# Relative-position tables built for two head groups at once, deeper q buffers, and context products issued whole

## What was changed

Tables are built in every second step for two groups: 24 fills, each of 8 products of 64 (or 56) moving columns, at every second sub-step from 14 on. `dt` and `qpk` have four buffers, `kpk` keeps three with loads and semaphores of its own. The loop over steps is unrolled by 12, not by 6. `values` issues a quad's products whole at one sub-step. `vraw` shares its memory with `rb`, and `relvs` with `ctxs`. Before the first step the tables of groups 0 and 1 are both made ahead of the row scores.

```diff
-XF = CH // (HB * NB)
+UNIT = 2
+XF = CH // (UNIT * HB * NB)
-JOIN_AT, INVERT_AT, SCALE_AT = 3, 8, 6
-TABLE_AT = {19 + f * 43 // DF: f for f in range(DF)}
-FIRST_TABLE_AT = {1 + f * (NT - 2) // DF: f for f in range(DF)}
+JOIN_AT, INVERT_AT, SCALE_AT, VALUES_AT = 3, 10, 7, 1
+TABLE_AT = {14 + f * 48 // DF: f for f in range(DF)}
+Q_BUFS, K_BUFS = 4, 3
...
-            def table(f, b3):
-                q = qpk[0:ROWS, b3].rearrange("r (h j a) -> r a h j", h=HB, a=P)
+            def table(f, b4):
+                q = qpk[0:ROWS, b4:b4 + UNIT].rearrange("r s (h j a) -> r a (s h) j", h=HB, a=P)
...
-            def values(q, half, b2):
+            def values(q, b2):
                 jb, c = QUADS[q]
-                begin, end = c * CH + half * CH // 2, c * CH + (half + 1) * CH // 2
-                for far, lo, hi in pieces(jb, c):
-                    lo, hi = max(lo, begin), min(hi, end)
-                    for h in range(HB if lo < hi else 0):
+                spans = pieces(jb, c)
+                for n, (far, lo, hi) in enumerate(spans):
+                    for h in range(HB):
                         mm = pe.matmul(ctxT[32 * h:32 * h + DK + 1, lo:hi], vs[:, b2, jb, :, far * HB + h],
                                        prob[:, q % RING * HB + h, lo - c * CH:hi - c * CH],
-                                       start=(FIRST[q] and half == 0), stop=False, skip_group_check=True)
-                if half == 1:
-                    mm.then_inc(pv_ok, 1)
-                elif WIN[q]:
-                    mm.then_inc(pv_begun, 1)
+                                       start=(FIRST[q] and n == 0), stop=False, skip_group_check=True)
+                        if n == h == 0 and WIN[q]:
+                            mm.then_inc(pv_begun, 1)
+                mm.then_inc(pv_ok, 1)
...
-                    if t % HB == 2 and t > HB:
+                    if t % HB == 3 and t > HB:
...
-                        values(t // HB - 1, 0, b2)
-                    if t % HB == 0 and t > HB:
-                        values(t // HB - 2, 1, b2)
+                        values(t // HB - 1, b2)
...
-                    if t in TABLE_AT and left >= 2:
-                        table(TABLE_AT[t], (i + 2) % 3)
+                    if t in TABLE_AT and tables:
+                        table(TABLE_AT[t], (i + UNIT) % Q_BUFS)
```

More of the change, by code:

```diff
@@ L651, in _ @@
         def _(pool):
-            for b in range(3):
+            for b in range(K_BUFS):
                 pool.memset(w["kpk"][ROWS:C_ROWS, b], 1.0).then_inc(pool_step, 1)
@@ L695, in attend @@
         vs = sb("vs", [P, 2, NB, DK + 1, 2 * HB])
-        vraw = sb("vraw", [P, NB, DK * HB])
-        dt = sb("dt", [P, 3, HB, NB, XW])
+        rb = sb("rb", [P, S])
+        vraw = rb[:, 0:NB * DK * HB].rearrange("p (j c) -> p j c", j=NB)
+        dt = sb("dt", [P, Q_BUFS, HB, NB, XW])
         top = dt[:].bitcast(BF16).rearrange("p b h j (x o) -> p b h j x o", o=2)[:, :, :, :, :, 1]
@@ L704, in attend @@
         ctxs = sb("ctxs", [P, S])
-        relvs = sb("relvs", [P, R, HB, NB])
+        relvs = ctxs[:].rearrange("p (a h i) -> p a h i", h=HB, i=NB)
         rs = sb("rs", [P, HB * S // P])
         rr = sb("rr", [P, HB * S // P])
-        rb = sb("rb", [P, S])
         pp = ctx.enter_context(nc.psum_tensor("pp", [P, 8 * CH], F32))
@@ L712, in attend @@
         S_BANKS, ST_BANKS, RELV_BANK, SPARE = (2, 3), (6, 4, 5), 4, 7
-        qk_in = [sem(f"qk_in{i}") for i in range(3)]
+        q_in, k_in = [sem(f"q_in{i}") for i in range(Q_BUFS)], [sem(f"k_in{i}") for i in range(K_BUFS)]
         v_in, vraw_free = sem("v_in"), sem("vraw_free")
@@ L731, in attend, with load_q, load_k @@
         blk = ctx.enter_context(nc.Block())
[L732 to L741, removed]
+        def load_q(sp, g, b4):
+            for n, part in enumerate(Q_PARTS):
+                sp.dma_start(qpk[n * DK:(n + 1) * DK, b4], dr["q"][part, bass.ds(g * DK, DK)]).then_inc(q_in[b4], 16)
+            sp.dma_start(qpk[ROWS:C_ROWS, b4], dr["c"][:, bass.ds(g * HB, HB)].rearrange("r h t -> r (h t)")).then_inc(q_in[b4], 16)
+        def load_k(sp, g, b3):
+            for n, part in enumerate(K_PARTS):
+                sp.dma_start(kpk[n * DK:(n + 1) * DK, b3], dr["k"][part, bass.ds(g * DK, DK)]).then_inc(k_in[b3], 16)
         def load_v(sp, g):
@@ L745, in load_v, with send_m @@
             sp.sem_inc(vraw_free, -1)
-            sp.dma_start(vraw[:], dr["v"][:, :, bass.ds(g * DK * HB, DK * HB)].rearrange("j p c -> p j c")).then_inc(v_in, 16)
-        def send_m(sp, b3):
+            sp.dma_start(vraw, dr["v"][:, :, bass.ds(g * DK * HB, DK * HB)].rearrange("j p c -> p j c")).then_inc(v_in, 16)
+        def send_m(sp, b4):
             sp.wait_ge(m_ok, 1)
@@ L751, in send_m, with with_tables @@
             for n, m in enumerate((m1, m2)):
-                sp.dma_start(qpk[ROWS + n:ROWS + n + 1, b3], m[:]).then_inc(m_in, 16)
+                sp.dma_start(qpk[ROWS + n:ROWS + n + 1, b4], m[:]).then_inc(m_in, 16)
         def run_steps(eng, step):
-            step(0, 0, True, 3)
-            n = (ngroups - 4) // 6 * 6
+            step(0, 0, True, 4)
+            n = (ngroups - 5) // 12 * 12
             if n:
-                with eng.Fori(0, n // 6) as turn:
-                    for k in range(1, 7):
-                        step(turn * 6 + k, k % 6, False, 3)
+                with eng.Fori(0, n // 12) as turn:
+                    for k in range(1, 13):
+                        step(turn * 12 + k, k % 12, False, 4)
             for g in range(n + 1, ngroups):
-                step(g, g % 6, False, min(3, ngroups - 1 - g))
+                step(g, g % 12, False, min(4, ngroups - 1 - g))
+        def with_tables(i, left):
+            return i % UNIT == 0 and left > UNIT
         @blk.sync
         def _(sp):
-            for g in range(3):
-                load_qk(sp, g, g)
+            for g in range(UNIT):
+                load_q(sp, g, g)
+            load_k(sp, 0, 0)
+            for g in range(UNIT, Q_BUFS):
+                load_q(sp, g, g)
+            for g in range(1, K_BUFS):
+                load_k(sp, g, g)
             sp.sem_inc(vraw_free, 1)
@@ L784, in finish @@
                 sp.sem_inc(recip_out, -16)
+                sp.wait_ge(vraw_free, 1)
                 for h in range(HB):
@@ L799, in step @@
                 if left >= 1:
-                    send_m(sp, (i + 1) % 3)
+                    send_m(sp, (i + 1) % Q_BUFS)
                 if left >= 2:
@@ L803, in step @@
                     sp.sem_inc(bufs_free, -1)
+                    if left >= 4:
+                        load_q(sp, g + 4, i % Q_BUFS)
+                    load_v(sp, g + 2)
                     if left >= 3:
-                        load_qk(sp, g + 3, i % 3)
-                    load_v(sp, g + 2)
+                        load_k(sp, g + 3, i % K_BUFS)
             run_steps(sp, step)
@@ L814, in _ @@
         def _(pe):
-            def table(f, b3):
-                q = qpk[0:ROWS, b3].rearrange("r (h j a) -> r a h j", h=HB, a=P)
+            def table(f, b4):
+                q = qpk[0:ROWS, b4:b4 + UNIT].rearrange("r s (h j a) -> r a (s h) j", h=HB, a=P)
                 if f == 0:
-                    pe.wait_ge(qk_in[b3], 16 * N_QK)
-                    pe.sem_inc(qk_in[b3], -16 * N_QK)
+                    for b in range(b4, b4 + UNIT):
+                        pe.wait_ge(q_in[b], 16 * (len(Q_PARTS) + 1))
+                        pe.sem_inc(q_in[b], -16 * (len(Q_PARTS) + 1))
                 else:
                     pe.wait_ge(dt_ok, f)
-                out = bank(SPARE).rearrange("p (x h j) -> p x h j", h=HB, j=NB)
+                out = bank(SPARE).rearrange("p (x h j) -> p x h j", h=UNIT * HB, j=NB)
                 for k in range(XF):
@@ L835, in table, with score_rows @@
                 mm.then_inc(d_full, 1)
-            def score_rows(t, b3):
+            def score_rows(t, b4, b3):
+                if t == 0:
+                    pe.wait_ge(k_in[b3], 16 * len(K_PARTS))
+                    pe.sem_inc(k_in[b3], -16 * len(K_PARTS))
                 h, ib, c = t // (NB * NC), t // NC % NB, t % NC
@@ L846, in score_rows @@
                     if lo < hi:
-                        mms.append((out[:, lo - c * CH:hi - c * CH], qpk[0:rows, b3, at:at + P],
+                        mms.append((out[:, lo - c * CH:hi - c * CH], qpk[0:rows, b4, at:at + P],
                                     kpk[0:rows, b3, h * S + lo:h * S + hi]))
@@ L850, in score_rows @@
                     o = ib % 4 * P
-                    mms.append((out[:, o:o + P], top[:, b3, h, ib, R:R + P], w["identb"][:]))
+                    mms.append((out[:, o:o + P], top[:, b4, h, ib, R:R + P], w["identb"][:]))
                 if ib and (ib - 1) // 4 == c:
                     o = (ib - 1) % 4 * P + P - R
-                    mms.append((out[0:R, o:o + R], top[:, b3, h, ib - 1, R + P:XW], w["identb"][:, P - R:P]))
```

(92 more changed lines are left out.)

## What the kernel has to compute

```python
Q, K, V = ((x @ W.T).reshape(B, S, H, dk) for W in (Wq, Wk, Wv))      # B 16, S 1024, H 16, dk 16
rel_idx = jnp.clip(pos[None, :] - pos[:, None], -32, 32) + 32
scores = jnp.einsum('bihd,bjhd->bhij', Q, K) * inv_sqrt_dk
scores = scores + jnp.einsum('bihd,ijd->bhij', Q, rel_k_emb[rel_idx]) * inv_sqrt_dk
attn = softmax(scores)
ctx = jnp.einsum('bhij,bjhd->bihd', attn, V) + jnp.einsum('bhij,ijd->bihd', attn, rel_v_emb[rel_idx])
```

## The kernel as it stood

| what | value |
|---|---|
| median of 3 runs | 6957.75 us |
| the profiled execution: time, span | 6944.32 us, 6942.6 us |
| TensorE matmul busy | 6326.4 us (91%) |
| TensorE weight load busy | 3563.4 us (51%) |
| VectorE busy | 4325.9 us (62%) |
| ScalarE busy | 3359.9 us (48%) |
| GpSimd busy | 1242.2 us (18%) |
| granted TensorE clock, mean | 0.951 of full |
| steps in the stretch 2000 to 5000 us (runs of L1081) | 36 |

### Profiler output for the unedited kernel

How to read it: one execution, slowest core, us unless ns; L and a number is a source line. 1 busy time by engine, 2 the same in 40 slices (tenths; PEclk the granted TensorE clock), 3 DMA queues, 4 the chain that set the end, 5 groups by cost and what they waited for, 6 DMA issues and landing times. The chain is left out here.

```text
span 6942.6 us, 188828 instructions
## 1 busy us (share of the span) xinstructions
PE 6326.4 (91%) x80204; PEld 3563.4 (51%) x80204; DVE 4325.9 (62%) x9393; ACT 3359.9 (48%) x5811; POOL 1242.2 (18%) x1295
## 2 busy tenths in 40 slices
PE   5876899999999999999999999999999999949887
PEld 2443455555555555555555555555555555435554
DVE  4554566666666666666666666666666666558885
ACT  2333355555555555555555555555555555512222
POOL 2333011111111111111111111111111111113433
PEclk8888799999999999999999999999999999979998
DMA  3444222222122122222222222222222222034443
GB/s 99 149 144 140 31 37 35 34 35 33 34 33 33 34 33 35 38 38 37 34 34 34 34 33 33 34 33 37 36 38 34 37 33 35 13 100 132 139 131 100
DMA packets 285287, 379.87 MB, mean 55 GB/s; under 512 B 135198, under 2 KB 220416, under 8 KB 271620
## 3 DMA queue, kind: packets, MB, share of 16 engines
q1 hardware_dynamic: 272132, 342.40, 23.2%
q0 software_dynamic: 12288, 25.21, 1.5%
HBM read 244.04 MB, written 129.62 MB: 54 GB/s over the span
## 5 line engine op out<-in xcount | busy, mean ns | idle before, releaser
L1075 DVE TENSOR_REDUCE tmax<-pp 128x1 f32<-128x512 f32 x4096 | 2769.9, 687 | 966.8 <-PE pp L859 937.5
L1041 ACT ACTIVATE prob<-pp 128x512 f32<-128x512 f32 x4096 | 2387.6, 597 | 1059.2 <-DVE pp L1111 852.0
L869 PE MATMUL pp<-qpk,kpk 98*128 98x512 bf16 (+7 forms) x5632 | 1621.0, 333 | 50.0 <-PEq L947 49.2
L859 PE MATMUL pp<-kpk,qpk 96*128 96x512 bf16 (+7 forms) x5632 | 1606.6, 330 | 12.6 <-DVE tmax L1075 7.2
L1111 DVE TENSOR_TENSOR pp<-pp,dt 128x160 f32<-128x160 f32 (+2 forms) x2560 | 799.8, 313 | 824.1 <-PE pp L869 806.9
L882 PE MATMUL pp<-prob,vs 128*17 128x256 f32 (+1 forms) x18432 | 1289.2, 366 | 25.6 <-PEq L977 24.8
L1151 POOL COPY dt<-prob 128x768 f32<-128x768 f32 (+2 forms) x640 | 434.5, 679 | 4568.7 <-PE pp L882 4568.7
L833 PE MATMUL pp<-qpk,rkp 96*128 96x28 bf16 (+1 forms) x12288 | 805.9, 232 | 46.7 <-PEq L821 39.3
L833 PEld LDWEIGHTS pp<-qpk,rkp 96*128 96x128 bf16 x12288 | 695.8, 114 | 260.6 <-issue 218.1
L869 PEld LDWEIGHTS pp<-qpk,kpk 98*128 98x128 bf16 (+1 forms) x5632 | 454.0, 100 | 725.1 <-issue 336.0
L859 PE MATMUL pp<-identb,dt 128*32 128x32 bf16 (+1 forms) x5632 | 806.5, 203 | 8.7 <-issue 8.7
(11 more groups left out here) (143 smaller groups left out, 4723.5 us busy)
## 6 DMA issues: line engine op xcount, KB each, us to landing
qpk<-q_parts SPq DMA_DIRECT2D x384, 128.0 KB
kpk<-k_parts SPq DMA_DIRECT2D x384, 128.0 KB
xin<-in_L_attn_x_dram SPq DMA_DIRECT2D x32, 1024.0 KB, 5.8
rb<-recip_by_head SPq DMA_DIRECT2D x256, 128.0 KB, 2.7
q_parts<-part SPq DMA_DIRECT2D x96, 256.0 KB, 2.2
k_parts<-part SPq DMA_DIRECT2D x96, 256.0 KB, 2.3
v_by_block<-vout SPq DMA_DIRECT2D x128, 128.0 KB, 1.7
vraw<-v_by_block SPq DMA_DIRECT2D x64, 256.0 KB, 7.8
```

What stands on the lines that cost most here:

```text
L859: mm = pe.matmul(o, l, r, start=(n == 0), stop=(n == len(mms) - 1), skip_group_check=True)
L869: mm = pe.matmul(out[:, lo - c * CH:hi - c * CH], kpk[0:rows, b3, at:at + P], qpk[0:rows, b3, h * S + lo:h * S + hi], start=(n == 0), stop ...
L1041: act.activation(prob[:, q % RING * HB + t % HB], bank(ST_BANKS[t % 3]), ACT.Exp, scale=SCALE).then_inc(exp_ok, 1)
L1075: v.tensor_reduce(tmax[:, t // NC, t % NC:t % NC + 1], bank(S_BANKS[t % 2]), AX, ALU.max).then_inc(s_free, 1)
```

## On the chip

The kernel now needs 1.5% less time.

| kernel | median | ratio to before, 95% interval |
|---|---|---|
| before (4 runs) | 6949.13 us | |
| changed (4 runs, 6832.74 to 6852.11) | 6845.07 us | 0.9847, 0.983 to 0.9864 |

The change makes the kernel 1.5% faster, 104 us; the prediction was 6863 us. The span of the profiled execution goes from 6942.6 to 6839.8 us.

A forecast was written before the change was run, and what follows sets the result against it. TensorE was taken to bound attention, at 83.3 us per step, unless VectorE is then slower. Gains of 75 us (1.2 us per group) and 30 us (loop turns), less 10 us (first tables), gave 95 us faster: 6863 us, range 6740 to 6960.

The forecast's parts named there:

- the rival that they set the price: Table products: should the weight load be the limit, each group saves up to 5 us, about 6600 us; no chance given.
- Table products: Attention's tables: strided reads of q limit; 64 columns cost 100 to 110 ns, halving the products saves under 1 us per group.
- Joined context products: Context products on TensorE: joining the halves saves about 0.13 us in 15 of 16 quads, 2 us per step.
- The loss in steps without tables: Odd steps: window quads meet VectorE's limit and 1 us bursts exceed two score banks; 0.6 to 1 us per group given back.
- the 1.2 forecast: Attention: gain left per group after the give-back in odd steps, 1.2 us, times 64: 75 us.
- Loop turns: Loop over steps: each turn costs 5.1 us; four turns instead of ten save 30 us.
- The tables before the first step: Before the first step: the tables of group 1 are no longer overlapped, 10 us lost.

## Review

### Why the prediction was right, and where it was not

The forecast was 6863 us, 95 us faster, as a sum of small terms; measured were 104 us. In the traces the main part of a step, from the join of the context to the last row maximum, became 1.0 us shorter, some 60 us in all; the rest of a step, with the relative values, became 1.0 us shorter too; the preparation and the first step gave 24 us back. The first of these was forecast, the second not, and the 30 us forecast for the loop did not show when the loop alone was changed. So the total came out close partly by luck.

The main cause of this modest result is the price of a table product. Building tables for two groups at once halves the products and their weight loads, but the price follows the moving columns, which lie 128 elements apart: 57 ns with 32 columns, 108 ns with 64. A bank fill went from 0.906 to 0.868 us, 0.04 us in 12 fills per group. That the stride is what costs is shown: with the same number of products on neighbouring columns a fill of the changed kernel takes 0.24 us and the kernel 6371.01 us. The weight loads are the same in that run, so the rival that they set the price (6600 us forecast) is ruled out.

- **Table products, forecast 100 to 110 ns with 64 columns, under 1 us saved per group.** Measured 108 ns and about 0.45 us. The price was read from one pair of rows, 28 against 32 columns under the same weight load, and that reading was right; the sum left the small saving out. That the weight load costs the same in both is borne out on neighbouring columns, where a fill took 0.41 us with 28 as with 32. The strided columns are 256 bytes apart, and neighbouring ones made the fill 3.6 times faster (0.868 to 0.24 us), a product 30 ns with 64 columns and 26 ns with 32; why the stride costs as much as it does, no run shows.
- **Joined context products, forecast 2 us less per step.** A quad (four sub-steps) went from 2 x 0.575 to 0.995 us, 0.155 us less where 0.13 was forecast. With the products in halves again and all else as changed, steps with tables grew by 2.1 us (72.2 to 74.3): there the saving counts in full, because tables packed into every second step keep TensorE the slower engine (with half of VectorE's row maximum gone these steps fell by only 0.9 us).
- **The loss in steps without tables, forecast 0.6 to 1 us per group, was too small.** Whole products lengthened these steps by 1.2 us (54.04 to 55.27) instead of shortening them by 2, as the burst empties the two banks of row scores: VectorE waits 0.5 us, then TensorE's weight loader waits for it, 9.0 us in a step against 1.8 with halves. Over both kinds of step joining gained 0.45 us, so some 1.6 of 2.1 us were lost. That VectorE holds these steps is shown: with the row maximum over half the columns they fell by 4.2 us, the others by 0.9. The main part gained 0.9 us in the medians and 1.0 in the means against the 1.2 forecast only because the table products, put at nothing in the sum, gave about 0.45 us too: the size is luck, the direction is not.
- **Loop turns, forecast 30 us: this step failed.** The wait at the loop's turn was read as a cost that goes with the turn. With the loop over 12 steps alone the kernel took 6928.82 us against 6933.01, a ratio of 0.9992 whose interval (0.9981 to 1.0002) excludes a saving of 30 us, though that wait had fallen from 49.2 to 31.5 us. A wait at one place of the instruction stream is no proof that it vanishes with the place.
- **What was not forecast** made up for it. The part of the step outside its main part became 1.0 us shorter. With the context products whole and nothing else changed it shortened by 0.8 us, and the kernel took 6899.09 us with no gain in its main part; with all changed but these products, it shortened by 0.5 us. With the loop over 12 steps alone the trace has 0.4 us less there as well, and the time did not fall, so differences of this size between single traces prove little. The changed program has 27,000 recorded instructions fewer in all, and its instruction queues moved 10.01 MB against 12.25; whether that is the reason stays open.
- **The tables before the first step, forecast a loss of 10 us, cost 24:** the first step's work began 15 us later, and the first step itself took 82.9 us against 74.2, as it now builds the tables of two groups and not of one.

Taken apart, the change nearly adds up in the traces. A step after the first took 83.2 us on average before, 82.3 with the context products whole and nothing else changed, 81.8 with everything changed but these products, and 81.1 with both. Within the main part it does not divide evenly: whole products gained nothing there while tables were spread over every step, and 2.1 us in the steps with tables once these were packed.

### What to carry to other kernels

Before products are merged to save their number, find two shapes that differ in moving columns only. Where the price per product scales with the columns, as here with 57 ns for 32 and 108 ns for 64, merging gains next to nothing (0.04 us of a fill of 0.906), and the layout of the moving operand is the place to work (0.24 us on neighbouring columns). A saving on an engine counts in the stages where that engine is the slower one; with the extra work packed into every second step, whole context products took 2.1 us off those steps and added 1.2 us to the others. Fewer, larger bursts are cheap only while the banks ahead of the next engine hold as much work as the burst lasts: here a burst of 1.00 us emptied two banks, and VectorE stood idle for 0.5 us.

### What the runs showed of the hardware

- The moving read of bf16 columns 256 bytes apart cost 57 ns a product for 32 columns (kernel before) and 108 ns for 64 (changed kernel), 1.6 ns per further column; side by side 26 and 30 ns in the two runs with neighbouring columns, 0.14 ns per further column.
- Weight loads of 128 columns, recorded at 97 ns on average in the kernel before with neighbouring columns, overlap so far that load and product together issued every 26 ns there (32 columns).
- The granted clock in the first step of the stage differed between two kernels that do the same kind of work before it: a mean of 0.91 in the changed kernel, 0.50 in the one with context products in halves, and that step took 83 and 121 us.
